# Graph network kernel: the adjacency transposes of VectorE divided 1, 2, 0, 0, 1, 0, 2, 2 over the eight slots of a period, and one scaling on ScalarE issued before the fifth exponential

### What does this kernel compute?

```python
Xp  = x @ W_a                                   # per graph
A   = Xp @ Xp.T
mag = norm(A, axis=2, keepdims=True)
A   = A / (mag * mag.T)
e   = where(A >= 0, A, -0.2 * A)
att = softmax(where(adj > 0, e, -9e15), axis=2)
x1  = layernorm(x + elu(att @ x + bias0))
out = layernorm(x1 + adj @ (x1 @ weight) + bias1)
```

### Which lines change?

The number of adjacency transposes in slots 0 to 7 of the periods j = 1 to 6 was 1, 1, 1, 1, 1, 1, 1, 1, with one more in slot 7 for j = 1 to 4. It becomes 1, 2, 0, 0, 1, 0, 2, 2, and the one more of j = 1 to 4 is in slot 1. Each period has as many as before; the first and the last period are as before. In the periods j = 1 to 6, ACT's `scale_xp(j + 1, 0)` is issued before `exp_of_scores(j, 4)` and no longer after it.

```diff
+    beside = (1, 2, 0, 0, 1, 0, 2, 2)
     turns = []
     done = 0
     for k in range(B * T):
         j, i = k // T, k % T
-        n = 0 if k < T - 1 else 2 if 1 <= j <= 4 and i == T - 1 else 1
+        if j == 0:
+            n = 1 if i == T - 1 else 0
+        elif j == B - 1:
+            n = 1
+        else:
+            n = beside[i] + (1 if i == 1 and j <= 4 else 0)
         turns.append(range(done, done + n))
         done += n
...
                     if i == 1 and nxt:
                         take_xp(j + 1, 1)
+                    if i == 4 and nxt:
+                        scale_xp(j + 1, 0)
                     if i == 3:
                         exp_of_h(j - 1, 1)
                     if i == 5:
                         normalise(x1, h, 0, j - 1, 1, x1_ready)
                     exp_of_scores(j, i)
...
-                    if i in (4, 5) and nxt:
-                        scale_xp(j + 1, i - 4)
+                    if i == 5 and nxt:
+                        scale_xp(j + 1, 1)
```

### What does the profiler show before the change?

How to read it: one execution, slowest core, us unless ns; L and a number is a source line. 1 busy time by engine, 2 the same in 40 slices (tenths; PEclk the granted TensorE clock), 3 DMA queues, 4 the chain that set the end, 5 groups by cost and what they waited for, 6 DMA issues and landing times.

```text
span 447.5 us, 13563 instructions
## 1 busy us (share of the span) xinstructions
PE 407.5 (91%) x5585; PEld 320.7 (72%) x5585; DVE 378.9 (85%) x856; ACT 263.3 (59%) x424; POOL 102.9 (23%) x161
## 2 busy tenths in 40 slices
PE   8698898999998999899998999989997999999872
PEld 7487696967966697766976689766977667577531
DVE  1478899998899988998899988997989979998723
ACT  2285656665557565676558655675657655465242
POOL 0202010311014410351112610253112601044062
PEclk9898999999999999999999999999999999999987
DMA  6968459688867769868897859877686748961311
GB/s 185 244 205 206 126 156 255 195 231 207 241 185 227 193 168 261 224 192 226 224 222 205 223 150 280 195 229 204 178 237 203 216 106 217 232 159 50 96 47 47
DMA packets 83133, 85.56 MB, mean 191 GB/s; under 512 B 7808, under 2 KB 74880, under 8 KB 83072
## 3 DMA queue, kind: packets, MB, share of 16 engines
q1 hardware_dynamic: 82096, 84.24, 71.3%
q10 hardware_dynamic: 976, 0.46, 0.4%
HBM read 80.48 MB, written 4.19 MB: 189 GB/s over the span
## 4 chain that ended last, share of the span: by engine, by line
PE 49%; DVE 33%; issue 7%; ACT 7%; DMA 2%; POOL 1%; SPq 0%; DVEq 0%; ACTq 0%; POOLq 0%
PE bank_u L418 16%; PE h_ps L404 12%; DVE masked L801 8%; DVE p_t L811 6%; DVE adj_t L822 4%; PE s_ps L370 3%; PE s_ps L377 3%; PE s_ps L376 3%; DVE masked L795 3%; ACT score L576 2%; DVE stats L848 2%; PE bank_e L321 2%; PE s_ps L380 2%; DVE xp_t L834 2%; PE bank_e L351 2%
## 5 line engine op out<-in xcount | busy, mean ns | idle before, releaser
L580 ACT ACTIVATE masked<-masked,neg_max 128x1024 f32<-128x1024 f32 x64 | 73.6, 1150 | 77.7 <-DVE neg_max L801 77.7
L418 PE MATMUL bank_u<-adj_t,x 128*128 128x512 f32 x224 | 101.7, 601 | 4.6 <-ACT x L603 4.3
L801 DVE CUSTOM_DVE_ANT_0 masked<-score,masked 128x1024 f32<-128x1024 f32 x64 | 78.2, 1221 | 27.8 <-ACT score L576 27.1
L404 PE MATMUL h_ps<-x_rep,p_t 32*128 32x129 f32 x3072 | 97.8, 275 | 0.0
L404 PEld LDWEIGHTS h_ps<-x_rep,p_t 32*128 32x128 f32 x3072 | 90.9, 188 | 8.7 <-issue 7.3
L576 ACT ACTIVATE score<-s_ps 128x1024 f32<-128x1024 f32 x64 | 65.2, 1019 | 39.9 <-PE s_ps L380 26.8
L822 DVE STREAM_TRANSPOSE adj_t<-adj_quad 128x1024 f32<-128x1024 f32 x64 | 77.9, 1224 | 2.6 <-DMA adj_quad<-in_adj_dram 2.6
L811 DVE STREAM_TRANSPOSE p_t<-masked 128x1024 f32<-128x1024 f32 x64 | 78.1, 1220 | 0.9
L418 PEld LDWEIGHTS bank_u<-adj_t,x 128*128 128x128 f32 x224 | 41.5, 193 | 49.8 <-issue 44.0
L729 POOL TENSOR_SCALAR var_eps<-mv 128x4 f32<-128x4 f32 x32 | 10.2, 318 | 204.6 <-DVE mv L852 204.2
L723 POOL TENSOR_TENSOR rmag<-magsq,neg_half 128x4 f32<-128x4 f32 x16 | 20.9, 1334 | 126.5 <-DVE magsq L834 126.5
(11 more groups left out here) (101 smaller groups left out, 526.4 us busy)
## 6 DMA issues: line engine op xcount, KB each, us to landing
adj_nat<-in_adj_dram SPq DMA_DIRECT2D x64, 512.0 KB, 4.9
adj_quad<-in_adj_dram SPq DMA_DIRECT2D x256, 128.0 KB, 3.1
x_rep<-in_x_dram SPq DMA_DIRECT2D x68, 128.0 KB, 4.3
x_nat<-in_x_dram SPq DMA_DIRECT2D x30, 128.0 KB, 3.4
out_dram<-z SPq DMA_DIRECT2D x56, 64.0 KB, 1.8
out_dram<-x1b SPq DMA_DIRECT2D x6, 64.0 KB, 1.8
x_nat<-in_x_dram ACTq DMA_DIRECT2D x2, 128.0 KB, 3.5
b_sb<-in_L_gnn_bias_dram SPq DMA_DIRECT2D x2, 64.0 KB, 5.3
```

The costliest lines, as they stand in the source:

```text
L404: mm = pe.matmul(h_ps[:, a, 0:F + 1], p_t[group, half, (a + s) % Q * T + t, :], rows_x, start=(c == 0), stop=(c == C - 1))
L418: mm = pe.matmul(dst[:], x1[:, m, :], adj_t[:, (j * 2 + half) % RING, m, :], start=(m == 0), stop=(m == T - 1))
L580: nc.scalar.activation(masked[:, i % 2], masked[:, i % 2], ACT.Exp, scale=-1.0, bias=neg_max[:, j % 2, i:i + 1]).then_inc(exp_ready, 1)
L801: nc.vector.tensor_tensor_reduce(masked[:, i % 2], score[:, kept(i)], masked[:, i % 2], -1.0, TOP, ALU.add, ALU.min, neg_max[:, j % 2, i:i ...
```

### How fast was the old version?

| what | value |
|---|---|
| time, median of 3 runs | 448.48 us (448.34 to 448.5) |
| the profiled execution: its own time | 449.36 us |
| the profiled execution: its span | 447.5 us |
| PE busy | 407.5 us, 91% |
| DVE busy | 378.9 us, 85% |
| ACT busy | 263.3 us, 59% |
| POOL busy | 102.9 us, 23% |
| chain that ended last, by engine | PE 49%, DVE 33%, issue 7%, ACT 7% |
| HBM | 189 GB/s over the span |

### What was expected?

PE was taken to bound the middle periods except in slots 3 to 5, where it stops for DVE. The gains, 3 x 0.5 + 2 x 1.5 = 4.5 us, gave 444.0 us, range 439.5 to 447.8.

### Did it help?

Change in run time: +0.47%.

| | before | after |
|---|---|---|
| time, median of 22 runs each | 448.49 us (446.74 to 450.75) | 451.06 us (446.9 to 453.33) |
| ratio after / before | | 1.0047, 95% interval 1.0031 to 1.0063 |
| span of the profiled execution | 447.5 us | 449.9 us |
| PE, DVE busy | 407.5, 378.9 us | 409.4, 379.4 us |
| DVE waits for natural adjacency tiles (adj_nat) | none | 4.7 us, 5 times |

The changed kernel is slower by 2.1 us (0.47% of 448.49, by the ratio; the two medians are 2.6 us apart). Its times scatter over 6.4 us, those of the kernel before over 4.0 us. One later execution, the one of 452.27 us with spread refills, was in a slower state and is left out of its ratio, though not of its median and range.

A forecast was written before the change was run, and what follows sets the result against it.

The forecast's parts named there:

- TensorE stops for VectorE in slots 3 to 5: Middle periods, slots 3 to 5: TensorE waits for VectorE five times, about 2.3 us a period.
- the change takes work out of them: Adjacency transposes of about 1.15 us each leave slots 2, 3 and 5 for slots 1, 6 and 7.
- 0.5 us was forecast: Gain reaching TensorE in each of three periods whose slot 1 holds three transposes: about 0.5 us.
- the sum before its rounding, 0.4 + 1.15 - 0.8: Per period: slot 2 yields 0.4 us, slot 3 yields 1.15, slot 2's maximum comes 0.8 late; rounded to about 0.5.
- 1.5 us was forecast: Periods j = 5 and 6: idle time covers slot 1's two transposes, so about 1.5 us come back in each.
- the period j = 1 changes nothing: Period j = 1: TensorE hardly waits there, so the 0.5 us gain was counted in three periods only.
- the transpose in slots 2 and 5 had filled the wait for the exponential: Slots 2 and 5: the transpose occupied VectorE during the 1.15 us exponential; removing it yields 0.4 us in slot 2.
- the most that the change could return: Upper limit on the gain from TensorE's waits in slots 3 to 5: 11.6 us, about 2.3 us a period.
- the scaling on ScalarE costs nothing: Before the fifth exponential: the moved scaling fits in ScalarE's idle 3.00 us and costs nothing.
- the way to slower: Slot 1's three transposes find tiles not loaded; VectorE slips about 1 us in four periods: 450 us; chance of slower 0.10.

### Why was the prediction wrong?

**The main cause.** The forecast was 444.0 us, faster by 4.5; the time was 451.06 us, slower by 2.1 by the ratio of all executions. The new order on VectorE gives most of what it was held to give, and more than that is lost because the natural adjacency tiles (the rows of the adjacency matrix that VectorE masks with) arrive late. SyncE's one queue waits for each adjacency transpose before it refills that buffer, so three transposes in slot 1 put twelve transfers (6.86 us in the queue, four in 2.71 us before) ahead of the next natural tile, which went out 5.1 us later than before (227.07 against 221.98 us in the period j = 4) and landed 1.8 us too late. In the profiled execution VectorE waited five times, 4.7 us, for such tiles, and never before the change. With the natural tiles issued one slot ahead, and nothing else moved, these waits were gone and the time was 447.94 us, ratio 0.9987 (0.9961 to 1.0014); with the refills of slot 1 issued one a slot it was 448.75 us, ratio 0.9996 (0.9963 to 1.003). The changed kernel itself has 1.0047 (1.0031 to 1.0063). So the order in which SyncE issues is shown to be the cause: the earlier issue takes the loss away clear of the noise, the spreading only just.

The bursts delay tiles in a second way: the same loads take longer to land, 5.7 us in place of 4.9 for a natural tile and 3.9 in place of 3.1 for a quarter, in the median. The late tile of the last period went out only 0.75 us later and was 1.4 us slower to land; with the refills of slot 1 issued one a slot the same tile landed in 5.9 us, though nothing was changed in the queue just ahead of it. How much each way costs was not measured apart.

**That TensorE stops for VectorE in slots 3 to 5, and that the change takes work out of them: right.** With only a quarter of each tile for the transposes loaded, the new order took 441.27 us and the old one 445.07 us, 3.8 us less. The forecast gain was 4.5 us. From slot 5 to slot 5 the traces with quarter loads have 51.08 us twice in place of 51.85 us, 0.8 us less where 0.5 us was forecast (the sum before its rounding, 0.4 + 1.15 - 0.8, gives 0.75), and 50.53 and 50.50 us, 1.3 us less where 1.5 us was forecast. TensorE's wait for the squares, 3.6 us before, is gone there.

**That the period j = 1 changes nothing: wrong by 0.8 us.** TensorE waited 0.83 us there for the transposed probabilities, behind slot 1's three transposes and the exponential laid bare in slot 2; it had no such wait before. With quarter loads the new order is 0.4 us behind the old one by slot 5 of j = 2, where the sum has it 0.5 us ahead; 0.2 us of this was there before the period j = 1.

**That the transpose in slots 2 and 5 had filled the wait for the exponential: right.** VectorE now waits 13 times and 8.8 us for it, mostly 0.6 us at a time. TensorE's wait for z (the second layer's sum), counted at 1.2 us a period in the most that the change could return, stayed at 1.1 us even with quarter loads; the transpose taken out of slot 5 stood behind z in VectorE's list.

**That the scaling on ScalarE costs nothing: right.** With the scaling in its old place the kernel took 450.15 us, ratio 1.0057 (1.0024 to 1.0091), as slow as with it moved.

**The step that failed: the sum took the loads to be in time.** It counted engines' work alone: "PE bounds the middle periods, except in slots 3 to 5". Where it did think of loads, in the way to slower, it looked at the tiles that slot 1 transposes, "about 1 us more in each of four periods", 450 us. That time was near the measured one by luck, for the stream was the wrong one: such a wait occurred in one period (1.2 us, j = 3), and the rest was the other stream, which needs nothing from the transposes and only stands behind them in the same queue. The old order gave no warning, since it has no wait for natural tiles. But its queue showed a tile issued at 221.98 us that took 9.0 us to land and was used at 233.96 us: 3.0 us to spare, against an issue 5.1 us later, 4.15 us of it by the burst. The shortfall is 2.1 us; the wait was 1.8 us, since VectorE itself came 0.2 us later and the tile landed 0.2 us faster.

**The size of the loss.** In the profiled executions, up to the end of the last period, the new order with full loads comes 7.0 us later than with quarter loads (411.69 against 404.64 us). The waits for natural tiles (4.7 us), the one wait of slot 1 (1.2 us) and one fall of TensorE's clock (1.7 us) make 7.6 us, some of it hidden. About 3 us of that are in the last period, where the order of the work is unchanged but the queue still carries the burst of the slots before: a tile 1.4 us late made TensorE idle 2.49 us where it had idled 1.00, and the granted clock fell (0.66 over the next 5 us, 1.00 before the change), so that eight matmuls took 5.40 us and not 3.70.

**What stays open.** Both mends (the natural tiles issued one slot ahead; the refills of slot 1 issued one a slot) end at the time before and not at the 3.8 us less that the new order is worth with quarter loads. Their traces show where the rest goes. Both wait once for a transposed tile in the period j = 3 (1.5 and 1.8 us); the stretch from slot 5 to slot 5 that ends there takes 53.75 and 52.97 us, where it takes 51.08 us with quarter loads, and the next three are within 0.2 us of those with quarter loads. The tail is no shorter (39.5 us in both, 38.9 before). The earlier issue also makes TensorE wait 0.5 us at the start, for rows of x that now go out later; the granted clock was then 0.53 over 5 us (1.00 in the changed kernel), and the kernel is 1.4 us behind the changed one by slot 5 of j = 1. That these make up the rest was not tested alone. Nor was it tested what part of the scatter (6.4 us in 22 runs) comes from the clock. The two go together in the ten executions with spread refills: 445.23 and 446.22 us at a mean granted clock of 0.986, 450.63 and 451.1 us at 0.972 and 0.971.

### What carries over to other kernels?

When work moves between stages, list what hangs on each moved instruction besides its reader: here each transpose also frees a buffer, and the queue that refills it is shared. For every load behind such a refill, take the times of issue, landing and use from the trace; from landing to use is the slack, and a later issue or a slower landing that exceeds it turns into a wait (here 3.0 us of slack in one period, 0.55 us in another). The slowest tile counts, not the median. Issue loads that are already free to go ahead of those that still wait for an engine.

### What was not expected of the hardware?

An equal wait did not cost an equal time. After 1.45 us of idle time the same 64 matmuls took 2.07 us in one trace (the changed kernel) and 3.71 us in another (natural tiles one slot ahead); after 2.49 us eight larger ones took 5.40 us in place of 3.70, after 2.21 us, in the kernel with the new division of the transposes but the scaling in its old place, the plain 3.70 us. Whether the granted clock falls to its lower level after a short stop is not told by the length of the stop in these traces.

Issuing is not free either: with all loads in place SyncE spent about 0.43 us on the median transfer of 128 KB and 0.43 to 0.45 us on most of 512 KB, so that the four transfers of one tile for the transposes mostly held the queue for 1.7 us or more where one natural tile of the same size held it for 0.45 us. With quarter loads the median transfer of 128 KB for the transposes held it for 0.31 to 0.33 us.
